# Issuing the products of two attention loops in column tiles of 32 and of 64

## The chip, the cores and the metric

The kernel runs on the eight cores of one Trainium2 chip. Each core computes 256 of the 2048 query rows and all that hangs on them, and there is no exchange between cores. The time is the device time of the slowest core in microseconds. TensorE (PE) multiplies, with its weight loads shown as PEld; VectorE is DVE, ScalarE ACT, GpSimd POOL, SyncE SP. A matmul holds up to 128 x 128 stationary values in the array, one output partition for each column of the array, and streams up to 512 moving columns past them; a tile of 32 or 64 columns uses a part of the array's width and writes 32 or 64 output partitions.

## The reference

```python
def reference(x, ctx_1024, g_xattn, g_ffn, ...):      # x 1x2048x256, ctx 1x1601x256
    x = x + tanh(g_xattn[0]) * L0_xattn(layernorm(x), ctx)     # 16 heads of 16, distance bias
    x = x + tanh(g_ffn[0])   * L0_ffn(layernorm(x))            # 256x256, block-quantised
    x = x + tanh(g_xattn[1]) * L1_xattn(layernorm(x), ctx, ctx)  # 16 heads of 64
    x = x + tanh(g_ffn[1])   * L1_ffn(layernorm(x))            # 8 experts, top 2
    return x

# both attentions
scores = einsum('bhqd,bhkd->bhqk', q, k) * scale (+ bias)
out = einsum('bhqk,bhkd->bhqd', softmax(scores), v)
```

## The kernel before

Each engine runs its own written-out program, held together by semaphores. The 1601 keys are cut into 13 tiles of 128 (the last has 65) for scores and values, and into four chunks of 401 or 400 columns for the maxima.

**First attention** (`attention(0)`, four iterations of four heads). Queries and keys are float16 in high and low parts stacked on 96 rows plus 13 rows for the position bias. An iteration has 26 units; a unit is one key tile for two heads. `score` makes the transposed scores of a unit, keys on the partitions, 512 columns (two heads of 256 queries), in one of two banks; ScalarE takes the exponential into one of eight slots of `PB` (L637); `weigh` multiplies values and exponentials (L1361, float32). A value block of a first-attention head is 32 columns wide, so the four heads' outputs stand in the four strips of 32 output partitions; two units after one another write all four. Between them PE makes for the next iteration the score chunks from which VectorE takes the row maxima (`chunk`, L1278 to L1289; the maximum is L871), and turns these maxima into rows (`turn_maxima`, L1303).

**Second attention** (`attention(1)`, eight iterations of two heads, 13 units each). Here `score` has two float16 products for each head, high and low (L1340, L1341), and a value block is 64 columns wide. In the full iterations PE also makes keys, values and queries for the iteration after next (`keys1`, `values1`, `queries1` through `split_product`, L1147 and L1224); the values' products stream only 128 columns each. Value products are taken in pairs of units, one pair in every second unit (`Layer.weighed`).

All of these are 128 array columns wide but the value products, the denominators of the second attention (L1375, 64) and `queries0` (96). The context in high and low float16 parts is `CTH` and `CTL`, `KP` the stacked keys of the first attention, `KAB` the three ring slots with keys of the second, each `CW` = 1604 columns wide. Around the loops stand the key products `keys0`, the transposes (`turn`), the feed-forward of the first layer, and at the end the experts.

## Time and profile before

| | us |
|---|---|
| median of 3 runs | 426.43 (425.75 to 427.33) |
| the profiled execution | 425.55 |
| its span on the slowest core | 423.6 |
| first attention's loop, core 5 | 24 to 141 |
| second attention's loop | 178 to 370 |
| experts and end | 370 to 424 |

The rows further down are of core 5, the slowest. Times of one instruction are from its start to its modelled end, and PE instructions overlap; for PE the distance from start to start says what one costs. All matmul rows name their shape as contraction rows * array columns, then the moving operand as rows x columns. A float32 product has two records. PE's granted clock is 0.99 of full over the span.

### The profile page before, as it was taken

Reading aid. Unit: us, or ns where it says so; the run is one execution under the profiler, and the core shown is the slowest. Engines: PE = TensorE matmul, PEld = TensorE weight load, DVE = VectorE, ACT = ScalarE, POOL = GpSimd, SP = SyncE. Lnnn points to the kernel's source line nnn. Section 1 sums busy time; section 2 is a strip of 40 time slices with the busy share of each in tenths; the row PEclk is TensorE's granted clock in tenths of the full one; section 3 lists DMA queues with packets and bytes.
Section 4 is the critical chain, followed back from the end, with each engine's and each line's share of the span. In section 5 each row is a group of like instructions: output and inputs, shape, how many; then the busy total and the mean of one; then the engine's idle time right before and its main releaser. Section 6 shows DMA issues by size and latency. Waiting matters only on the chain.

```text
span 423.6 us, 8737 instructions; the slowest of 8 cores (421.8 to 423.6 us)
## 1 busy us (share of the span) xinstructions
PE 399.6 (94%) x3422; PEld 256.2 (60%) x3422; DVE 315.9 (75%) x607; ACT 254.4 (60%) x477; POOL 162.1 (38%) x156
## 2 busy tenths in 40 slices
PE   5988999999999997899999999999999988999997
PEld 5566544444343775555675766757657544588886
DVE  4798798949755778877978889788797889566443
ACT  3664777575788346666756668575775556216442
POOL 1321210079900400458654655537555682000000
PEclk9899999999999999999999999999999999899999
DMA  7958930000000105102113121131111600000000
GB/s 182 207 107 215 271 105 2 2 1 3 2 2 0 40 2 137 42 2 74 31 36 101 39 60 43 40 100 40 51 50 40 171 29 2 2 0 2 2 2 26
DMA packets 14618, 23.93 MB, mean 56 GB/s; under 512 B 1211, under 2 KB 9788, under 8 KB 14564
## 3 DMA queue, kind: packets, MB, share of 16 engines
q1 hardware_dynamic: 14161, 23.09, 20.6%
q8 instruction: 27, 0.44, 0.4%
q10 hardware_dynamic: 416, 0.28, 0.3%
q14 instruction: 14, 0.11, 0.1%
HBM read 17.37 MB, written 0.26 MB: 42 GB/s over the span
## 4 chain that ended last, share of the span: by engine, by line
PE 75%; DVE 12%; ACT 5%; issue 4%; DMA 3%; SPq 0%; POOL 0%; ACTq 0%; DVEq 0%; POOLq 0%
PE bank L1147 24%; PE bank L1361 16%; PE bank L1340 6%; DVE MX L871 6%; PE bank L1341 5%; PE bank L1289 5%; PE bank L1332 3%; ACT PB L637 3%; PE bank L1282 3%; PE bank L1391 3%; DMA U<-ctx_t 2%; PE bank L1138 2%; PE bank L1224 1%; PE bank L1185 1%; PE bank L1326 1%
## 5 line engine op out<-in xcount | busy, mean ns | idle before, releaser
L871 DVE TENSOR_REDUCE MX<-bank 128x1 f32<-128x400 f32 (+1 forms) x256 | 133.3, 565 | 44.7 <-PE bank L1289 30.0
L637 ACT ACTIVATE PB<-bank 128x512 f32<-128x512 f32 (+1 forms) x208 | 120.6, 595 | 61.7 <-PE bank L1341 36.0
L509 POOL TENSOR_TENSOR ACC<-ACC,PB 128x512 f32<-128x512 f32 (+1 forms) x77 | 105.8, 1375 | 68.9 <-ACT PB L637 33.4
L1361 PE MATMUL bank<-PB,U 128*32 128x256 f32 (+2 forms) x520 | 48.0, 391 | 0.1
L1361 PE MATMUL bank<-PB,R 128*64 128x256 f32 (+1 forms) x312 | 43.4, 397 | 0.0
L1340 PE MATMUL bank<-QA,R 128*128 128x256 f16 (+1 forms) x156 | 38.9, 278 | 0.2 <-ACT PB L637 0.2
L1341 PE MATMUL bank<-QB,R 128*128 128x256 f16 (+1 forms) x156 | 38.4, 274 | 0.0
L1147 PE MATMUL bank<-W1H,CTL 128*128 128x128 f16 (+1 forms) x208 | 36.3, 219 | 0.0
L1147 PE MATMUL bank<-W1H,CTH 128*128 128x128 f16 (+1 forms) x208 | 36.3, 219 | 0.0
L1147 PE MATMUL bank<-W1L,CTH 128*128 128x128 f16 (+1 forms) x208 | 36.3, 219 | 0.0
L852 DVE SCALAR_TENSOR_TENSOR R<-bank,R 64x400 f16<-64x400 f32 (+1 forms) x48 | 27.6, 575 | 8.6 <-ACT R L571 7.3
L1282 PE MATMUL bank<-U 109*128 109x400 f16 (+2 forms) x128 | 32.6, 314 | 0.7 <-DVE MX L871 0.5
L1332 PE MATMUL bank<-U 109*128 109x512 f16 (+1 forms) x88 | 32.1, 386 | 0.4
L894 DVE RECIPROCAL REC<-bank 128x64 f32<-128x64 f32 x48 | 24.8, 537 | 10.1 <-PE bank L1371 8.9
L1289 PE MATMUL bank<-R,QA 128*128 128x401 f16 (+1 forms) x96 | 28.9, 335 | 2.5 <-DVE QA L863 1.0
L571 ACT ACTIVATE R<-bank 64x400 f16<-64x400 f32 (+1 forms) x48 | 24.0, 500 | 7.2 <-PE bank L1147 6.1
L1361 PEld LDWEIGHTS bank<-PB,R 128*64 128x64 f32 (+1 forms) x312 | 19.1, 138 | 15.0 <-issue 7.2
L748 ACT ACTIVATE PB<-bank 128x512 f32<-128x512 f32 (+1 forms) x32 | 17.0, 605 | 17.7 <-PE bank L1147 17.7
L1340 PEld LDWEIGHTS bank<-QA,R 128*128 128x128 f16 (+1 forms) x156 | 15.4, 99 | 18.7 <-issue 13.1
L1361 PEld LDWEIGHTS bank<-PB,U 128*32 128x32 f32 (+2 forms) x520 | 14.5, 113 | 19.8 <-issue 13.5
L588 ACT ACTIVATE R<-bank 128x512 f32<-128x512 f32 (+1 forms) x24 | 12.1, 514 | 20.8 <-PE bank L1147 20.8
L451 POOL TENSOR_SCALAR U<-ACC 96x512 f16<-96x512 f32 x6 | 3.8, 636 | 52.8 <-ACT ACC L530 52.8
(194 smaller groups left out, 801.3 us busy)
## 6 DMA issues: line engine op xcount, KB each, us to landing
S<-w SPq DMA_DIRECT2D x14, 512.0 KB, 5.5
R<-R SPq DMA_DIRECT2D x12, 200.1 KB, 3.0
U<-W1H SPq DMA_DIRECT2D x6, 200.1 KB, 4.2
U<-ctx_t SPq DMA_DIRECT2D x3, 400.0 KB, 9.2
R<-wk SPq DMA_DIRECT2D x1, 1024.0 KB, 9.2
R<-wv SPq DMA_DIRECT2D x1, 1024.0 KB, 11.7
WQ<-wq SPq DMA_DIRECT2D x1, 1024.0 KB, 14.4
WO<-wo SPq DMA_DIRECT2D x1, 1024.0 KB, 16.8
```

The costliest lines, as they stand in the source:

```text
L509: nc.gpsimd.tensor_tensor(out=ACC[0:kr, n % 2, :], in0=ACC[0:kr, n % 2, :], in1=PB[0:kr, s % PR, :], op=ALU.add).then_inc(p_added, 1)
L637: nc.scalar.activation(PB[0:kr, s % PR, :], SBANK[s % 2][0:kr, :], ACT.Exp, scale=L.scale).then_inc(exp_done[l], 1)
L852: nc.vector.scalar_tensor_tensor(out=KAB[s][rows, 1, j, c0:c0 + w], in0=bank[rows, 0:w], scalar=1 / WSCALE, in1=KAB[s][rows, 0, j, c0:c0 + ...
L871: nc.vector.tensor_reduce(MX[:, i, qt, ch:ch + 1], MBANK[l][c % len(MBANK[l])][:, 0:w], axis=AX.X, op=ALU.max).then_inc(mx_reduced[l], 1)
L894: nc.vector.reciprocal(REC[:, at], EBANK[:, at]).then_inc(rec_done[l], 1)
L1147: last = mm(o, lhs[x](k), rhs[y](k), start=i == 0, stop=i == len(steps) - 1)
L1282: last = mm(o[:, after:w], QP[0:TERMS, p, at], KP[0:TERMS, p, c0 + after:c0 + w], start=True, stop=True)
L1289: last = mm(o[:, 0:w], QA[:, s, at], KAB[s][:, 0, j, c0:c0 + w], start=True, stop=True)
L1332: last = mm(o[0:kr, :], KP[0:TERMS, p, kt], QP[0:TERMS, p, :], start=True, stop=True)
L1340: mm(o[0:kr, cols], KAB[r][:, 0, j, kt], QA[:, r, cols], start=True, stop=False)
L1341: last = mm(o[0:kr, cols], KAB[r][:, 1, j, kt], QB[:, r, cols], start=False, stop=True)
L1361: last = mm(OBANK[rows, 0:TC], v, PB[0:kr, s % PR, TC * j:TC * j + TC], start=t == 0, stop=t == KT - 1)
```

## The change

Every product of the loops is issued by a new helper `tiled(wide, ...)` in pieces of 32 (first attention) or 64 (second) array columns, each with the same moving operand, and with the semaphore on the last piece only. `keys0`, `turn`, the products of the first feed-forward, `keep_clock` and the experts stay 128 wide. Tiles of the last, shorter key tile are read at full width, so `CTH`, `CTL`, `KP` and `KAB` become 1664 columns wide and their padding is cleared: three fills on GpSimd near the start, one more for each ring slot. The load of the key rows, the last context chunk on ScalarE and VectorE, and PE's first chunk wait for them.

```diff
-CW = C + 3
+CW = KT * P
...
             load(QP[MAXROW:TERMS, :, :], a["query_rows"], qconst_loaded)
+            sp.wait_ge(pads, 3)
             load(KP[MAXROW:TERMS, :, 0:C], a["key_rows"], kconst_loaded)
...
+            for X_ in (CTH, CTL, KP):
+                nc.gpsimd.memset(X_[:, :, C:CW], 0.0).then_inc(pads, 1)
...
+                nc.gpsimd.memset(KAB[s][:, 0, :, C:CW], 0.0).then_inc(ring_cleared, 1)
...
+            def tiled(wide, o, lhs, rhs, rows=P, **flags):
+
+                for at in range(0, rows, wide):
+                    last = mm(o[at:at + wide], lhs[:, at:at + wide], rhs, **flags)
+                return last
...
-                    last = mm(o, lhs[x](k), rhs[y](k), start=i == 0, stop=i == len(steps) - 1)
+                    last = tiled(wide, o, lhs[x](k), rhs[y](k), rows, start=i == 0, stop=i == len(steps) - 1)
...
-                                     only=None if third is None else range(2 * third, 2 * third + 2))
+                                     only=None if third is None else range(2 * third, 2 * third + 2), wide=64 if p else 32)
...
-                    last = mm(o[:, after:w], QP[0:TERMS, p, at], KP[0:TERMS, p, c0 + after:c0 + w], start=True, stop=True)
+                    last = tiled(32, o[:, after:w], QP[0:TERMS, p, at], KP[0:TERMS, p, c0 + after:c0 + w], start=True, stop=True)
...
-                    last = mm(o[:, 0:w], QA[:, s, at], KAB[s][:, 0, j, c0:c0 + w], start=True, stop=True)
+                    last = tiled(64, o[:, 0:w], QA[:, s, at], KAB[s][:, 0, j, c0:c0 + w], start=True, stop=True)
...
-                        last = mm(o[0:kr, :], KP[0:TERMS, p, kt], QP[0:TERMS, p, :], start=True, stop=True)
+                        last = tiled(32, o[:, :], KP[0:TERMS, p, kt], QP[0:TERMS, p, :], rows, start=True, stop=True)
...
-                        mm(o[0:kr, cols], KAB[r][:, 0, j, kt], QA[:, r, cols], start=True, stop=False)
-                        last = mm(o[0:kr, cols], KAB[r][:, 1, j, kt], QB[:, r, cols], start=False, stop=True)
+                        tiled(64, o[:, cols], KAB[r][:, 0, j, kt], QA[:, r, cols], start=True, stop=False)
+                        last = tiled(64, o[:, cols], KAB[r][:, 1, j, kt], QB[:, r, cols], start=False, stop=True)
...
-                    last = mm(EBANK[:, 0:TC], SEL[:, :], OO[:, 0, :], start=True, stop=True)
+                    last = tiled(32, EBANK[:, 0:TC], SEL[:, :], OO[:, 0, :], start=True, stop=True)
...
-                    last = mm(o, OO[:, 1, P * i:P * i + P], WO0[:, n, :] if l == 0 else WO1[:, n, :], start=True, stop=True)
+                    last = tiled((32, 64)[l], o, OO[:, 1, P * i:P * i + P], (WO0, WO1)[l][:, n, :], start=True, stop=True)
```

`queries0`, `values0`, `queries1`, `turn_maxima` and the blocks of the bias are changed in the same way. `weigh` and the denominators of the second attention are as before.

PE in a full iteration of the second attention, around a visit to the value products (`bank<-PB,R`); the first number behind the names is the output partitions, which are the array columns. Before:

```order
L1340 MATMUL bank<-QA,R 128x256
L1341 MATMUL bank<-QB,R 128x256
L1340 MATMUL bank<-QA,R 128x256
L1341 MATMUL bank<-QB,R 128x256
L1375 MATMUL bank<-ACC,ONES 64x256 x2
L1289 MATMUL bank<-U,QA 128x400
L1361 MATMUL bank<-PB,R 64x256 x4
L1340 MATMUL bank<-QA,R 128x256
L1341 MATMUL bank<-QB,R 128x256
```

And after, where `L1146` is the helper and `L1375` the value product:

```order
L1146 MATMUL bank<-QA,R 64x256 x2
L1146 MATMUL bank<-QB,R 64x256 x2
L1146 MATMUL bank<-QA,R 64x256 x2
L1146 MATMUL bank<-QB,R 64x256 x2
L1389 MATMUL bank<-ACC,ONES 64x256 x2
L1146 MATMUL bank<-U,QA 64x400 x2
L1375 MATMUL bank<-PB,R 64x256 x4
L1146 MATMUL bank<-QA,R 64x256 x2
L1146 MATMUL bank<-QB,R 64x256 x2
```

The order is the same; each 128-wide row is two of 64, and the four changes of width in the piece are gone.

PE in the first attention, around a visit (`bank<-PB,U`). Before:

```order
L1332 MATMUL bank<-U 128x512
L1282 MATMUL bank<-U 128x400 x2
L1361 MATMUL bank<-PB,U 32x256 x4
L1332 MATMUL bank<-U 128x512
L1278 MATMUL bank<-U 128x128
L1279 MATMUL bank<-IDP,XTAB 128x128
```

After:

```order
L1146 MATMUL bank<-U 32x512 x4
L1146 MATMUL bank<-U 32x400 x8
L1375 MATMUL bank<-PB,U 32x256 x4
L1146 MATMUL bank<-U 32x512 x4
L1146 MATMUL bank<-U 32x128 x4
L1146 MATMUL bank<-IDP,XTAB 32x128 x4
```

Each product is four, also the short ones of 128 columns.

PE between the loops, where untiled work stands among tiled; after:

```order
L1146 MATMUL bank<-CTH,W1L 64x401 x2
L1170 MATMUL bank<-IDF,Y 128x128 x4
L1505 MATMUL bank<-FFB_ROW,ONES 128x256 x2
L1146 MATMUL bank<-CTH,W1H 64x400 x2
```

All of these were 128 wide before, so the piece had no change of width and has two now.

## Rows read from the trace of the kernel before

**Rows 1.** The page: span, and PE's busy time, share and instructions

```profile
span 423.6 us, 8737 instructions; the slowest of 8 cores (421.8 to 423.6 us)
PE 399.6 (94%) x3422; PEld 256.2 (60%) x3422; DVE 315.9 (75%) x607; ACT 254.4 (60%) x477; POOL 162.1 (38%) x156
```

**Rows 2.** Busy time by iteration: stretch, its length, engines, clock, DMA share, GB/s

```profile
66.00:92.00 26.00, 25.19 (x228) 11.74 (x226) 19.34 (x40) 17.99 (x34) 5.13 (x8) 1.00 0.01 2
...
118.50:140.80 22.30, 21.37 (x176) 8.71 (x174) 13.24 (x25) 17.79 (x35) 2.45 (x2) 1.00 0.07 17
...
248.30:275.20 26.90, 26.90 (x239) 17.90 (x238) 22.03 (x37) 17.90 (x35) 15.03 (x12) 1.00 0.21 56
...
328.90:349.10 20.20, 18.81 (x137) 10.32 (x134) 16.32 (x26) 11.68 (x20) 14.82 (x12) 1.00 0.39 105
349.10:370.00 20.90, 18.66 (x130) 10.38 (x130) 16.16 (x23) 9.52 (x17) 3.36 (x2) 0.92 0.00 1
```

**Rows 3.** Timeline of PE, second loop: start, length (us), line, operands

```profile
260.04 0.33 PE L1289 MATMUL bank<-R,QA 128*128 128x400 f16 x1
...
261.31 0.28 PE L1340 MATMUL bank<-QA,R 128*128 128x256 f16 x1
...
261.76 0.33 PE L1289 MATMUL bank<-R,QA 128*128 128x401 f16 x1
261.93 0.33 PE L1147 MATMUL bank<-CTH,W1H 128*128 128x400 f16 x1
```

**Rows 4.** Timeline of PE: first and last pair of that visit

```profile
260.30 0.44 PE L1361 MATMUL bank<-PB,R 128*64 128x256 f32 x2
...
261.00 0.39 PE L1361 MATMUL bank<-PB,R 128*64 128x256 f32 x2
```

**Rows 5.** Timeline of PE, a visit in the first loop

```profile
111.34 0.34 PE L1282 MATMUL bank<-U 109*128 109x400 f16 x1
111.61 0.64 PE L1361 MATMUL bank<-PB,U 128*32 128x256 f32 x8
...
111.85 0.40 PE L1361 MATMUL bank<-PB,U 128*32 128x256 f32 x4
112.19 0.60 PE L1332 MATMUL bank<-U 109*128 109x512 f16 x2
```

**Rows 6.** Timeline of PE: a change of number type; products of 128 columns

```profile
170.01 0.33 PE L1289 MATMUL bank<-R,QA 128*128 128x401 f16 x1
170.18 0.59 PE L1224 MATMUL bank<-YT,WQ 128*128 128x256 f32 x2
...
170.78 0.22 PE L1147 MATMUL bank<-W1H,CTH 128*128 128x128 f16 x1
170.84 0.22 PE L1147 MATMUL bank<-W1L,CTH 128*128 128x128 f16 x1
```

**Rows 7.** Waits, 42 to 140 us: who waited for whom, us in total, times, longest

```profile
PEld bank L1332 <- ACT PB L637: 16.7, 41, 0.6
...
PEld bank L1361 <- issue: 10.7, 37, 0.4
```

**Rows 8.** Weight loads by shape (count, busy us, mean ns, idle), and a timeline

```profile
L1147 PEld LDWEIGHTS bank<-W1H,CTH 128*128 128x128 f16 x192 | 18.8, 98 | 1.0
...
L1361 PEld LDWEIGHTS bank<-PB,R 128*64 128x64 f32 x288 | 17.8, 138 | 13.3 <-issue 5.9 <-ACT PB L637 1.4
...
L1147 PEld LDWEIGHTS bank<-W1H,CTH 128*65 128x65 f16 x16 | 1.8, 112 | 0.0
...
109.69 0.16 PEld L1361 LDWEIGHTS bank<-PB,U 128*32 128x32 f32 x8 [0.18 <-issue]
```

**Rows 9.** Timeline of PE: the first product of the first loop

```profile
23.96 0.22 PE L1278 MATMUL bank<-U 109*128 109x128 f16 x1 [1.69 <-DMA U<-W1H]
```

**Rows 10.** Timeline of PE: the router's products of 8 columns

```profile
379.02 0.45 PE L1147 MATMUL bank<-RTP,Z 128*128 128x8 f16 x12
```

**Rows 11.** Timeline of POOL at the start

```profile
11.49 1.30 POOL L426 TENSOR_TENSOR RS<-VE,ROOT 128x2 f32<-128x2 f32 x1 [8.66 <-DVE VE L768]
```

More of the change, by code:

```diff
@@ L689, in _ @@
                 act.wait_ge(ctx_loaded[i], 16)
+                if i == NCH - 1:
+                    act.wait_ge(pads, 1)
                 nc.scalar.activation(CTH[:, :, c0:c0 + w], CT[:, :, c0:c0 + w], ACT.Copy).then_inc(ctx_high, 1)
@@ L1138, in keep_clock, with split_product @@
                     mm(bank[:, 0:P], IDF[:, :], IDF[:, :], start=True, stop=True)
-            def split_product(o, lhs, rhs, parts=KC, only=None, low_last=False):
+            def split_product(o, lhs, rhs, parts=KC, only=None, low_last=False, wide=P, rows=P):
                 steps = [(k, x, y) for k in range(parts) for x, y in PARTS]
@@ L1184, in queries0 @@
                 for k in range(KC):
-                    last = mm(o, WQ0[:, k, cols], YT[:, k, :], start=k == 0, stop=k == KC - 1)
+                    last = tiled(32, o, WQ0[:, k, cols], YT[:, k, :], MAXROW, start=k == 0, stop=k == KC - 1)
                 last.then_inc(q0_mm, 1)
@@ L1196, in values0 @@
                     pe.wait_ge(v0_evac, t - 2)
-                split_product(v0_bank(t)[0:kr, 0:E], [lambda k, X_=X_: X_[:, k, t * P:t * P + kr] for X_ in (CTH, CTL)],
-                              [lambda k, W=W: W[:, 1, k, :] for W in (W0H, W0L)]).then_inc(v0_mm, 1)
+                split_product(v0_bank(t)[:, 0:E], [lambda k, X_=X_: X_[:, k, t * P:t * P + P] for X_ in (CTH, CTL)],
+                              [lambda k, W=W: W[:, 1, k, :] for W in (W0H, W0L)], rows=-(-kr // 32) * 32, wide=32).then_inc(v0_mm, 1)
             def keys1(p, c, third=None):
@@ L1216, in values1 @@
                     at = P * (t - VTILES[i][0])
-                    last = split_product(bank[0:kr, at:at + P], [lambda k, X_=X_: X_[:, k, t * P:t * P + kr] for X_ in (CTH, CTL)],
-                                         [lambda k, W=W: W[:, 1, k, cols] for W in (W1H, W1L)])
+                    last = split_product(bank[:, at:at + P], [lambda k, X_=X_: X_[:, k, t * P:t * P + P] for X_ in (CTH, CTL)],
+                                         [lambda k, W=W: W[:, 1, k, cols] for W in (W1H, W1L)], wide=64)
                     if t == VTILES[i][1] - 1:
@@ L1223, in queries1 @@
                 for k in range(KC) if half is None else (half,):
-                    last = mm(query_bank(p)[:, 0:TC], WQ1[:, k, p * P:p * P + P], YT[:, k, :], start=k == 0, stop=k == KC - 1)
+                    last = tiled(64, query_bank(p)[:, 0:TC], WQ1[:, k, p * P:p * P + P], YT[:, k, :], start=k == 0, stop=k == KC - 1)
                 if half in (None, KC - 1):
@@ L1302, in turn_maxima @@
                         at = TC * j + P * i
-                        last = mm(EBANK[:, at:at + P], MS[:, j, i, :], IDH[:, :], start=True, stop=True)
+                        last = tiled((32, 64)[l], EBANK[:, at:at + P], MS[:, j, i, :], IDH[:, :], 64, start=True, stop=True)
                 last.then_inc(m_turned[l], 1)
@@ L1309, in score @@
                 kr = keys(t)
-                kt = slice(t * P, t * P + kr)
+                kt, rows = slice(t * P, t * P + P), -(-kr // 32) * 32
                 if s >= 2:
@@ L1325, in score @@
                             own = block % NT == t
-                            last = mm(o[:, cols], KP[0:TERMS, p, kt], QP[0:TERMS, p, cols], start=True, stop=not own)
+                            last = tiled(32, o[:, cols], KP[0:TERMS, p, kt], QP[0:TERMS, p, cols], start=True, stop=not own)
                             if own:
-                                last = mm(o[:, cols], IDP[:, p, :], XTAB[:, t, j, :], start=False, stop=j > 0)
+                                last = tiled(32, o[:, cols], IDP[:, p, :], XTAB[:, t, j, :], start=False, stop=j > 0)
                             if own and j == 0:
-                                last = mm(o[:, cols], IDP[:, p, :], XTAB[:, t, 2, :], start=False, stop=True)
+                                last = tiled(32, o[:, cols], IDP[:, p, :], XTAB[:, t, 2, :], start=False, stop=True)
                     else:
-                        last = mm(o[0:kr, :], KP[0:TERMS, p, kt], QP[0:TERMS, p, :], start=True, stop=True)
+                        last = tiled(32, o[:, :], KP[0:TERMS, p, kt], QP[0:TERMS, p, :], rows, start=True, stop=True)
                 else:
```

19 lines of the change are left out of this document (11 added, 8 removed).

## The prediction

> **What bounds the kernel now.** I read the page's busy shares first: TensorE (PE) is busy 94% of the span, VectorE 75%, ScalarE 60% [rows 1]. Then I cut the span into the iterations of the two attention loops and read each engine's busy time there. In a full iteration of the second loop (five of eight are like this) PE is busy 26.90 of 26.90 us, VectorE 22.03, ScalarE 17.90 [rows 2]. Nothing but PE limits that stretch. In the first loop PE is busy 25.19 of 26.00 us, with VectorE at 19.34 and ScalarE at 17.99; in its last iteration it is 21.37 of 22.30 against ScalarE's 17.79 [rows 2].
>
> A busy PE need not be streaming, since an instruction's recorded duration includes its way through the array. So I looked at start times. Value products (`weigh`, L1361) are the only products in the loops whose output is 32 or 64 columns of the array wide, beside the denominators; all others are 128 wide. Before such a visit: the 400-column maximum chunk starts at 260.04; elsewhere such a chunk is followed after 0.17 us (261.76, 261.93) [rows 3]; here the first value product starts at 260.30, that is 0.26 later, so 0.09 us pass with nothing streaming. Its first pair is recorded with 0.44 us where the last has 0.39 [rows 4], which puts another 0.05 in front. On the way out the last pair starts at 261.00 [rows 4]; the visit holds four rounds, and four rounds from 260.35 with 261.00 as the fourth give 0.216 a round, so it has streamed at 261.22, and the score product starts at 261.31 [rows 3]: 0.09 more. A visit in the second loop costs 0.23 us of nothing. In the first loop: a 400-column product that starts at 111.34 has streamed after 0.17, at 111.51; the value products start at 111.61, their second round at 111.85, which is 0.24 later instead of 0.216; its last tile, 0.02 behind the first, has streamed at 112.09, and the score starts at 112.19 [rows 5]: 0.10, 0.02 and 0.10, together 0.22 us.
>
> Is it the width or the number type (value products are float32, their neighbours float16)? At 170.01 and 170.18 a 401-column float16 product is followed by a 128-wide float32 one after 0.17 us, as if it were float16 [rows 6]. So the type costs nothing and the width does. The Trainium skill, TensorEngine Tiling (Array Packing), Key Properties, says that changing the tiling mode drains the engine; by that rule the trace agrees.
>
> **The change part by part.** *Removed.* In the order of the built program the width changes 224 times before, 112 visits: 51 in the first loop, 61 in the second. After it, 19 times. First loop: 51 x 0.22 = 11.2 us. Second: 61 x 0.24 = 14.6 us (0.23 as read, plus 0.01 that a score product's record has too much after the change). Together 25.8 us of PE's time, which is the ceiling.
>
> What of it lies on the path: the five full iterations hold 43 of the 61 visits, 10.3 us. There PE goes from 26.9 to 24.8 us while VectorE needs 22.0, so PE still bounds; I keep 9.8. The other 18 visits stand in iterations where PE is not full (18.81 of 20.20 and 18.66 of 20.90 [rows 2]) and where other waits take up some of what is saved: half, 2.2 of 4.3. In the first loop PE waited for ScalarE's exponentials before a score product in 41 places, against 37 visits entered with only the change of width ("issue") before them [rows 7]; part of that wait was in the shadow of the change, and once it is gone the exponential is late next. ScalarE needs 1.2 us for two units there, and PE in units without chunks less than that. I keep two thirds, 7.5 of 11.2. Kept: 9.8 + 2.2 + 7.5 = 19.5 us.
>
> *Added, streaming.* Every 128-wide product becomes four of 32 or two of 64 that read the same moving columns. If they run side by side the stream takes no longer. In the first loop eight value products of 256 columns in four tiles take two rounds of 0.216 us, in the second eight in two tiles take four [rows 4, 5]: tiles do run side by side, each next one starting some 7 ns later (eight loads within 0.16 us [rows 8]). That is float32, at half the column rate of float16; two float16 tiles ask for no more columns a second than four float32 tiles do, which the rows show, while four float16 tiles ask for twice as many, which they don't. I take full overlap for both; the bounds for the first loop are nothing and a doubling (a rival, below).
>
> *Added, weight loads.* The 64-column float32 load takes 138 ns, the float16 one of 128 columns 98, the one of 65 columns 112 [rows 8]. Products of 128 moving columns follow one another every 0.056 us (170.78, 170.84) [rows 6], and PE keeps this pace with the 65-column loads too, since a load runs under the product before it. The Trainium skill (TensorE: Matmul & The Clock Gate, Weight-path perf modes) says that fast weight load needs the full 128 columns and so goes with this change. By that rule the 624 value-filling products of the second attention could only slow if a 64-column load outgrew 56 ns; the 65-column rows say that it does not, so I put nothing. If each lost 6 ns it would be 3.7 us, and that stays in the range.
>
> *Added, PE instructions.* 5850 matmuls in the program instead of 2882, and a float32 one is two records. In the first loop (24 to 141 us [rows 2, 9]) 2724 pairs of load and product then run in 117 us, 43 ns a pair; in the value-filling products 28 ns a pair. The fastest pace of many in a row in the trace is 56 ns a pair [rows 6], and it is set by the stream; bursts go faster: 7 ns a pair over eight [rows 8], and 25 ns over twelve with 8 moving columns (0.45 us less one product's way through the array, 0.17, by eleven [rows 10]). I take issue to be free, with the price in the rivals.
>
> *Added, changes of width at the seams* between tiled and untiled work: 19, at 0.10 to 0.14 us, some of them in waits (transposes, normalisation): 1.5 us on the path. *Added, lateness:* the semaphore is on the last tile, 20 ns behind the first of four. It counts where somebody waits for PE or PE restarts after a wait: about 45 such places in the first loop and a few in the second, 1.2 us.
>
> *Added around it:* padding of the context and key tiles to 1664 columns by three small fills on GpSimd, ahead of the key-row load, the last context chunk and the first row products. GpSimd is idle for 8.66 us at that time [rows 11], so they are hidden; what queues behind the load's wait on SyncE is three small loads needed 15 us later. A small fill more for each ring slot: GpSimd has the room.
>
> **Sum.** 19.5 - 1.5 - 1.2 = 16.8 us. The profiled execution took 425.55 (span 423.6 [rows 1]), the median of the runs is 426.43; from the first it gives 408.8, from the second 409.6. I take 409.
>
> **The rivals.** *Other engines take over more* (ScalarE in the first loop, VectorE in the second): 40% of 11.2, 70% of 10.3, a quarter of 4.3 kept, 12.8 - 2.7 = 10 us saved, 416. For it: the 41 waits. Against it: the full iterations have no idle PE time at all.
>
> *Each tile product has a floor.* If a start takes 0.025 us, as in the densest same-tile burst [rows 10], a 128-column product in four tiles takes 0.10 instead of 0.056; there are 192 of them in the first loop, 8.7 us, and sixteen of 145 columns, 0.6: 409 becomes 418. Against it stand the 7 ns between different tiles [rows 8]. The Trainium skill (TensorE: Matmul & The Clock Gate, "Wait — 56ns, not 53.3ns?") states this floor of about 25 ns from start to start however small the product.
>
> *PE is fed too slowly, and the kernel is slower.* Side-by-side tiles only help if loads and products arrive fast enough, for longer than a queue holds. It decides above 43 ns a pair in the first loop and above 28 ns in the value products of the second. At the 56 ns that is the fastest sustained pace shown, the first loop takes 2724 x 0.056 = 152 instead of 117 us and the 624 value products add 0.056 each, 35, of which a third may be made up between them: 426 + 35 + 23, less some 15 that the missing changes give back, 470; just past the point, some 430. Four float16 streams that don't fit side by side end in the same region: the first loop streams float16 for about 75 us (117 less 52 visits of 0.43 us, 11 of changes and some 8 of waits). The same page of the skill, same section, has about 62 ns of sequencer work for each matmul in one decode setting; by that figure the first loop alone would add 52 us.
>
> *The gap stays*, because it belongs to something else that sets the value products apart (their bank, their two operands): nothing gained, 1 to 3 us lost, 425 to 429.
>
> **How the numbers follow.** The forecast's own case, 404 to 413: 0.60. Other engines take over, 413 to 419: 0.15. Floor, about 418: 0.05. Gap stays: 0.05. Slower: 0.15. The lower end is the ceiling with seams, 426 - 25.8 + 1 = 401; the upper end takes in takeover and floor together with some slow loads, 421; outside lie 0.05 + 0.15. Below the half per cent that a measurement of this kernel can tell from no change (424.3): 0.80; within it 0.05; above 0.15.
>
> **What would show it.** Right: in the profile after, a score product follows the value products of a full iteration within 0.22 us of their last round, the full iteration shrinks from 26.8 to about 24.8 us, the first loop's from 26.0 to about 24, value-filling products still pace at 0.056 us in pairs 7 ns apart, and PE's wait for exponentials grows in the first loop. Wrong: 128-column products in four tiles at 0.10 us (floor); PE gaps inside products with nothing waited for (feeding); full iterations above 25.5 us with idle PE ended by VectorE or ScalarE (takeover).

## The result, and the profile after

The changed kernel takes 421.42 us (median of 4, 420.55 to 423.79) against 426.09 for the kernel before beside it: ratio 0.9896, 95% interval 0.9849 to 0.9942. The forecast was 409, its range 401 to 421: right that it is faster, but by 4.7 us where 17 were expected, and 0.4 us outside the range. In some executions of every kernel one die shows a lower granted clock and takes some per cent longer; the times given here are of the others.

The page of the changed kernel, the lines that answer to [rows 1], and its instruction queue, which was no part of the rows before (there it read `q8 instruction: 27, 0.44, 0.4%`):

```profile
span 419.4 us, 14881 instructions; the slowest of 8 cores (414.6 to 419.4 us)
PE 384.2 (92%) x6490; PEld 286.9 (68%) x6490; DVE 315.6 (75%) x607; ACT 253.9 (61%) x477; POOL 164.9 (39%) x162
...
q8 instruction: 51, 0.84, 0.8%
```

PE's busy time fell by 15.4 us, but the span by only 4.2: idle PE time has been made. The other pair of numbers to look at is loads and products: 2 x 6490 now, 2 x 3422 before, and the instruction packets of the DMA engines grew with them from 27 to 51, which is one packet of 16 KB for about 254 loads and products in both (2 x 6490 / 51, 2 x 3422 / 27).

The same iterations as in [rows 2] (stretch, its length, busy time and count of PE, PEld, DVE, ACT and POOL, clock, DMA share, GB/s), changed kernel, core 5:

```profile
45.70:76.00 30.30, 23.15 (x546) 14.39 (x534) 20.00 (x39) 17.91 (x33) 4.00 (x5) 0.94 0.37 115
76.00:101.00 25.00, 23.31 (x566) 13.41 (x566) 19.24 (x41) 17.89 (x35) 5.74 (x9) 1.00 0.02 4
101.00:124.70 23.70, 21.29 (x526) 11.18 (x526) 19.14 (x40) 16.54 (x30) 22.30 (x35) 1.00 0.01 3
124.70:145.00 20.30, 19.55 (x398) 9.87 (x398) 12.28 (x24) 17.86 (x35) 1.98 (x3) 1.00 0.01 2
201.40:227.60 26.20, 25.54 (x417) 21.86 (x415) 22.68 (x37) 17.77 (x36) 18.50 (x14) 1.00 0.20 58
227.60:252.90 25.30, 25.18 (x417) 21.10 (x415) 21.60 (x37) 17.70 (x34) 14.94 (x11) 1.00 0.21 60
```

From one iteration's first exponential to the next one's, the same way for both kernels, I get the table that the rest of the document works with (core 5; "gap" is last exponential of the first loop to first of the second, "rest" the last two iterations of the second loop):

| us | L0 it. 0 | 1 | 2 | 3 | gap | L1 start | five full | rest |
|---|---|---|---|---|---|---|---|---|
| before | 23.5 | 26.0 | 24.6 | 21.5 | 40.1 | 16.9 | 5 x 26.8 | 38.0 |
| after | **30.3** | 25.0 | 23.8 | 20.3 | 40.7 | 15.7 | 5 x 25.5 | 34.1 |

Everything in the loops is shorter but the first iteration, which is 6.8 us longer (3.9 on core 0: 27.4). There PE is busy 23.15 of 30.30 us. One entry needs care: the 38.0 of "rest" before holds some 1.6 us that core 5 lost to a lower clock (0.92 in the last stretch of [rows 2]). On the cores whose clock stayed at 1.00 there "rest" is 35.8 to 36.5, so the change takes some 2.3 us from it and not 3.9.

The timeline of PE in that iteration (start, length, line, operands, idle before and its releaser):

```profile
52.00 0.54 PE L1146 MATMUL bank<-U 109*32 109x512 f16 x6
52.22 0.38 PE L1375 MATMUL bank<-PB,U 128*32 128x256 f32 x1
57.05 0.42 PE L1375 MATMUL bank<-PB,U 128*32 128x256 f32 x4 [4.46 <-issue]
57.30 0.38 PE L1146 MATMUL bank<-U 109*32 109x512 f16 x1
```

"issue" means that no semaphore was waited for. The pause falls inside one visit, behind one value product of eight whose operands are all there. Another such stands at 46.8 us (1.91 us) and one at 39.9 (1.5); the other cores have theirs between 34 and 55, 0.4 to 3.6 us each, and cores 4 and 7 one more of 0.5 us at 74 and 75. The kernel before has none in these places. Behind the long one PE is slower too (windows of core 5):

```profile
52.60:57.00 4.40, 0.00 (x0) 0.00 (x0) 1.00 (x2) 1.06 (x3) 1.88 (x2) 1.00 0.91 334
57.00:61.00 4.00, 3.94 (x47) 2.24 (x50) 1.05 (x2) 1.84 (x4) 0.00 (x0) 0.57 0.07 23
61.00:64.00 3.00, 3.00 (x79) 2.13 (x74) 2.51 (x6) 1.61 (x3) 0.00 (x0) 1.00 0.00 0
```

After 4.4 us with nothing to do the granted clock of the next 4 us is 0.57 on average, most of it at the lower level (1.2 GHz), and then 1.00 again: that is some 1.7 us more. And the DMA share in the pause is 0.91, with 334 GB/s. The view of the DMA queues (queue, packets, MB, share of 16 engines), first for 47.4 to 54.6 us, then for 54.6 to 57.1:

```profile
q1 hardware_dynamic: 1423, 2.30, 97.8%
q14 instruction: 1, 0.01, 0.3%
```

```profile
q1 hardware_dynamic: 660, 0.67, 77.5%
q8 instruction: 1, 0.02, 2.4%
```

For 7 us the weight loads (`wk1`, `wv1`, `wo0`, `ffn_w`, `wq1`, `wo1`, all issued by SyncE in a row between 37 and 42 us) fill the DMA engines and no packet of queue 8 comes; one starts at 54.7, lands 0.96 us later, and PE goes on 1.35 us behind that. The pause at 46.8 ends in the same way behind a packet that starts at 46.4. So do all of them: the eight cores have 17 pauses of 0.98 us and more in this trace, and each ends 1.3 to 1.6 us after a packet of queue 8 has landed, with the DMA engines 0.89 or more busy with other traffic in the microsecond before that packet starts. The packets themselves take 0.9 us at best beside bulk loads as without them (0.91 at 46.4, 0.90 at 64.1); what is late is their start.

That gives **theory A**: PE's instructions are themselves fetched by the DMA engines; at 45 loads and products a microsecond (566 + 566 in 25.0 us above, against 228 + 226 in 26.0 before [rows 2]) PE uses up a packet in under 6 us, and when the next one queues behind bulk loads, PE stands still. **Rivals**: B, PE can't be fed so fast whatever the DMA engines do; C, the loads hurt in another way than by instructions, or it is only the stacked keys; D, the pauses belong to column tiles or narrow weight loads, not to the rate.

### The profile page after: what moved, and what is told of

Its sections match the earlier page's. It is cut to its first block, busy times and chain, and to the rows that moved or that the text cites. A ratio compares the mean times of both kernels' runs of the same rounds, so it can differ in the third digit from the quotient of the medians.

```text
span 419.4 us, 14881 instructions; the slowest of 8 cores (414.6 to 419.4 us)
## 1 busy us (share of the span) xinstructions
PE 384.2 (92%) x6490; PEld 286.9 (68%) x6490; DVE 315.6 (75%) x607; ACT 253.9 (61%) x477; POOL 164.9 (39%) x162
## 4 chain that ended last, share of the span: by engine, by line
PE 56%; DVE 28%; issue 7%; ACT 5%; DMA 2%; POOL 0%; SPq 0%; ACTq 0%; DVEq 0%; POOLq 0%
PE bank L1146 45%; DVE MX L879 11%; PE bank L1375 9%; DVE R L860 3%; DVE REC L902 3%; ACT PB L641 3%; DMA U<-ctx_t 2%; PE bank L1152 2%; DVE U L951 1%; DVE WQ L951 1%; DVE ACC L936 1%; DVE ACC L964 1%; DVE W1H L951 1%; DVE U L860 1%; ACT ACC L534 1%
## 5 line engine op out<-in xcount | busy, mean ns | idle before, releaser
L879 DVE TENSOR_REDUCE MX<-bank 128x1 f32<-128x400 f32 (+1 forms) x256 | 132.7, 563 | 42.8 <-PE bank L1146 42.0
L1146 PE MATMUL bank<-U 109*32 109x128 f16 (+4 forms) x1304 | 76.1, 304 | 10.0 <-issue 3.4
L1146 PEld LDWEIGHTS bank<-U 109*32 109x32 f16 x1304 | 35.5, 97 | 38.2 <-ACT PB L641 16.5
L1375 PE MATMUL bank<-PB,U 128*32 128x256 f32 (+2 forms) x520 | 50.7, 384 | 4.7 <-issue 4.5
L1375 PE MATMUL bank<-PB,R 128*64 128x256 f32 (+1 forms) x312 | 41.7, 380 | 0.0
L1146 PE MATMUL bank<-QA,R 128*64 128x256 f16 x312 | 39.7, 273 | 0.8 <-ACT PB L641 0.5
L1146 PE MATMUL bank<-QB,R 128*64 128x256 f16 x312 | 39.6, 272 | 0.0
L1146 PE MATMUL bank<-W1H,CTH 128*64 128x128 f16 x416 | 36.8, 219 | 0.0
L1146 PE MATMUL bank<-W1H,CTL 128*64 128x128 f16 x416 | 36.7, 219 | 0.0
L1146 PE MATMUL bank<-W1L,CTH 128*64 128x128 f16 x416 | 36.7, 219 | 0.0
L1146 PE MATMUL bank<-R,QA 128*64 128x401 f16 (+1 forms) x192 | 30.9, 338 | 2.5 <-DVE QA L871 1.1
L902 DVE RECIPROCAL REC<-bank 128x64 f32<-128x64 f32 x48 | 24.8, 537 | 9.7 <-PE bank L1146 8.6
L1375 PEld LDWEIGHTS bank<-PB,U 128*32 128x32 f32 (+2 forms) x520 | 22.6, 116 | 11.9 <-issue 5.5
L1375 PEld LDWEIGHTS bank<-PB,R 128*64 128x64 f32 (+1 forms) x312 | 23.9, 137 | 5.4 <-ACT PB L641 0.3
L1146 PEld LDWEIGHTS bank<-W1H,CTH 128*64 128x64 f16 x416 | 24.9, 110 | 1.2 <-issue 0.8
```

The lines of the kernel that those rows point to most:

```text
L879: nc.vector.tensor_reduce(MX[:, i, qt, ch:ch + 1], MBANK[l][c % len(MBANK[l])][:, 0:w], axis=AX.X, op=ALU.max).then_inc(mx_reduced[l], 1)
L902: nc.vector.reciprocal(REC[:, at], EBANK[:, at]).then_inc(rec_done[l], 1)
L1146: last = mm(o[at:at + wide], lhs[:, at:at + wide], rhs, **flags)
L1375: last = mm(OBANK[rows, 0:TC], v, PB[0:kr, s % PR, TC * j:TC * j + TC], start=t == 0, stop=t == KT - 1)
```

## The experiments

**1 and 2. Spread the loads, in both kernels.** The same edit on SyncE, ahead of the loads that follow the stacking:

```
             for n in range(1, L0.iters):
+                if n > 1:
+                    sp.wait_ge(scored[0], 2 * n - 2)
                 stack(n, slice(0, C), stacked[n])
+            sp.wait_ge(scored[0], 6)     # wk1; wv1 at 9, wo0 and ffn_w at 14, wq1 at 24, wo1 at 34
```

> The changed kernel with one edit on SyncE: the loads that stand behind the key stacking of the first loop (two stacks, wk1, wv1, wo0, ffn_w, wq1, wo1) are issued one by one during the first two iterations instead of all at about 40 us; each still lands ahead of its first use. Theory A (TensorE's instructions, twice as many now, are fetched through the same DMA engines, and the fetches come late while bulk loads fill them): the pauses of TensorE with nothing waited for in 34 to 57 us (8 us on core 5, 5 on core 0) and the half clock behind the last shrink to under 2 us, the first iteration goes from 30.3 to about 24 us, the time from 421.4 to 414 to 417. Rival B (TensorE's instructions cannot come faster whatever the DMA engines do): the pauses stay, 421. Rival C (something that the stacked keys or VectorE cause): the pauses move with the stacks, the total stays within 1 us.

> The kernel before with the same later loads: the control. Theory A: it had no such pauses, so it gains nothing, 425.5 to 427. A gain of 3 us or more would mean that the later loads help in another way (memory ports, other engines) and that the first of this pair says nothing about instruction fetch.

Changed kernel with it: 415.64 us, ratio to the kernel before 0.974 (0.9717 to 0.9763). Kernel before with it: 426.62, ratio 1.0002 (0.9982 to 1.0021). The same edit gives 5.8 us to the one and nothing to the other: B falls, and later loads as such are no gain. Iteration 0 takes 22.3 us (core 5) and 23.0 (core 0). But iteration 1 takes 26.4 us on core 5 and 26.7 on core 0 instead of 25.0 and 24.7; the timeline of core 0 shows a new pause there:

```profile
71.39 0.62 PE L1382 MATMUL bank<-PB,U 128*32 128x256 f32 x7
73.81 0.38 PE L1382 MATMUL bank<-PB,U 128*32 128x256 f32 x1 [1.80 <-issue]
```

It stands behind the densest burst of tile products, the opening of iteration 1 (72 loads and products a microsecond over 5 us), and the packet that ends it started with `wq1` (unit 24) in flight. On core 4 the last bulk packet had landed 1.1 us before the late packet started.

**3, 4 and 5. Where the tiles are.** A flag in `tiled`; while it is false, products are 128 wide. It is false until the first loop has ended (3), until iteration 0 has ended (4), or from the end of the first loop on (5):

```
+            tiling = [False]
             def tiled(wide, o, lhs, rhs, rows=P, **flags):
+                wide = wide if tiling[0] else P
```

> The changed kernel with 128-wide products until the end of the first loop, tiled products from the filling behind it on: only the second attention is changed. Theory A, with the trace of the changed kernel: the second loop keeps its gain of about 9.7 us, the first loop is as before, no pauses: 416 to 418, faster than the full change. Rival (the second loop's gain depends on the first loop's changed widths, or the pauses are no loss): 421 or more.

> The changed kernel with 128-wide products up to the end of iteration 0 of the first loop, tiled from iteration 1 on, when the bulk loads are done. Theory A: no pauses, first iteration as before (23.5 us), iterations 1 to 3 keep their 3.3 us, second loop its 9.7: 412 to 414. Rival B (tiled products outrun the instruction stream anywhere): pauses appear in iterations 1 to 3, 417 to 421.

> The changed kernel with tiled products up to the end of the first loop and 128-wide ones behind it: the first attention alone is changed. From the runs so far: the second attention alone gave 418.2 against 427.0 (8.8 us), iterations 1 to 3 of the first loop 3.3 us, and the full change 421.4. Theory A: the pauses of 34 to 57 us are in it and outweigh what the first loop gains: 427 to 432, no gain or a loss. Rival (the two halves add up otherwise, the first loop's change is a gain by itself): 422 to 425.

Measured: the second attention alone 417.50 (ratio 0.9794, 0.9769 to 0.9818); tiled from iteration 1 on, 414.58 and 415.06 (0.9721, 0.970 to 0.9742); the first attention alone 430.51 (1.0088, 1.0065 to 1.0111), a **loss** of some 4 us. Half of the change gives more than all of it, and the version that leaves only iteration 0 and what is ahead of it alone gives most. Its iterations: 23.5, 24.6 to 25.4, 23.8, 20.3. From 45 us to the end of the first loop the eight cores have two pauses over 0.4 us, of 0.67 (core 2) and 0.56 (core 7), both at 70 us, behind the burst that opens iteration 1 and with no bulk load in flight: at 66 loads and products a microsecond the stream of instructions is at its limit by itself.

**6. The bulk loads outside the first loop**: `wk1` at unit 7, `wv1` 11, `wo0` and `ffn_w` 15, and

```
+            sp.wait_ge(scored[0], L0.iters * L0.units)
             load(WQ1[:, :, :], a["wq1"]..., wq1_loaded)
```

> The changed kernel with the loads further apart than in the spread version: wk1, wv1, wo0 and ffn_w one by one in iteration 0, wq1 and wo1 only after the last score product of the first loop (some 140 us; wq1 is needed at about 164). In the spread version (415.6 us) the pauses of 34 to 57 us had gone, and a new one of 1.0 to 2.0 us stood at 70 to 72 us, behind the densest burst of tile products (the opening of iteration 1) while wq1 was in flight; an instruction packet began 0.2 us before that pause and it ended 1.1 us after the packet had landed. Theory A: the pause at 72 shrinks to the 0.3 us that it has in the version that starts in iteration one, iteration 1 goes from 26.5 to about 25.0 us, the time to 413 to 415. Rival B (the burst outruns the stream by itself): the pause stays at 1 to 2 us, 415 to 416.

417.32 us (0.9782, 0.9766 to 0.9798): slower than either case that I expected. Iteration 1 did what theory A says: 25.0 us (25.0 to 25.4 on the eight cores), the pause at 72 down to 0.5 or less. But the pause moved to where the loads had gone: 2.4 us at 142.2 on core 0, 1.8 and 1.1 at 143 and 149 on core 5, 3.6 at 143.4 on core 7; and cores 3, 4 and 6 have one of 1.3 to 2.4 us at 60 to 61, where a packet comes late behind bulk traffic. I had taken the stretch between the loops for harmless; it is full of tiled products too (57 loads and products a microsecond ahead of the pause).

**7. Four times the products, no tile.** The kernel before, chunk and score products of the first loop cut along the moving columns:

```
+            def quarters(o, lhs, rhs, **flags):     # four products, each a quarter of rhs's columns
-                    last = mm(o[:, after:w], ...)
+                    last = quarters(o[:, after:w], ...)
```

> The kernel before, all products 128 wide, but the maximum chunks and the score products of the first loop (t from 2 on) cut into four along the moving columns (100 or 128 each): about as many TensorE instructions as the changed kernel, no column tile. Theory A (it is the number of instructions): pauses of 1 us and more with nothing waited for at 34 to 57 us, as in the changed kernel; the cut itself costs about 0.05 us for each of some 130 products (four starts at 0.056 instead of 0.17 to 0.22), 6 us or less, so 430 to 438 us. Rival D (the pauses belong to column tiles or to 32-column weight loads): no pauses, 427 to 433, the iterations longer by the same amount each.

429.12 us (1.0063, 1.004 to 1.0087), no pauses. As it is, this speaks for D; but it ran at 25 to 31 loads and products a microsecond, not at 45, so it tells only that this rate is not enough.

**8 and 9. Put the traffic somewhere else.** `wq1` and `wo1` loaded four times, from unit 42 on, in both kernels:

```
+            sp.wait_ge(scored[0], 42)
+            for again in range(4):     # each load waits for the one before of its kind
+                load(WQ1[:, :, :], ..., wq1_loaded)
+                load(WO1[:, :, :], ..., wo_loaded[1])
```

> The changed kernel, with wq1 and wo1 loaded four times over (8 MB, always one in flight behind the other) from unit 42 of the first loop on, some 90 to 120 us, a stretch that ran without pauses. Theory A: pauses of TensorE with nothing waited for appear there, 5 to 12 us in sum, while those at 40 to 57 shrink a little since wq1 and wo1 are gone from there; the time 425 to 433. Rival B or C (bulk loads don't matter, or only the stacks do): no pauses there, 417 to 421.

> The kernel before with the same 8 MB from unit 42 on. Theory A: its instruction packets are 12 to 16 us apart instead of 4 to 8, the stream keeps ahead or nearly so: 426 to 429, pauses of under 1 us. If it slows by as much as the changed kernel, the extra traffic costs in another way (ports, memory) and not through the instruction rate.

The changed kernel: 423.68 (422.13 to 426.29; ratio 0.9914, 0.9889 to 0.9938). That is 2.3 us over the changed kernel and under the 425 to 433 that I expected; the pauses came, 5.8 us in sum on core 0, but in part in place of those at 40 to 57 us. Core 0, without a pause in this stretch in the changed kernel, now shows:

```profile
101.53 0.23 PE L1152 MATMUL bank<-IDP,XTAB 128*32 128x128 f16 x2 [3.11 <-issue]
```

and two more, 0.6 and 2.1 us, at 108 and 115; iteration 2 goes from 23.8 to 30.5 us (28.3 on core 5, 27.7 to 30.5 on all eight). The kernel before with the same 8 MB: 426.36, ratio 0.9997 (0.9983 to 1.0011), and no pause in this stretch. So the pauses go where bulk traffic goes, and only in the kernel with the dense instructions.

**10. Instructions that do no work**: waits on a long-set semaphore ahead of each product, in the kernel before. The program calls `wait_ge` eight times, which leaves some four instructions of two waits each.

> The kernel before, no column tile, all products as they were, with instructions put on TensorE's queue that do no work: ahead of each product up to the end of the first loop four waits on a semaphore that has long been set. The kernel before issues 15 to 18 loads and products a microsecond in the first 116 us, the changed one 46, the quartered version 25 to 31 (that one had no pauses, so it did not reach the point, or the cause is another); with the waits it is about 47 instructions a microsecond. Theory A (the number of instructions): pauses of 1 us and more with nothing waited for at 34 to 57 us and the packets of instructions 5 to 8 us apart; 432 to 450, part of it the waits' own time. Rival D (the pauses belong to column tiles or narrow weight loads): no such pauses; each product may be a little later, evenly in all iterations.

691.3 us, and uninformative on A and D. 3484 such instructions added 265 us, 0.076 us each, with what the lower clock costs in it (0.85 over the span); fewer loads and products came in a microsecond than in the kernel before, and most packets lasted 15 to 23 us.

**11. Two tiles of 64 in the first attention.** The expectation says that the second attention is 128 wide; as built it stayed in tiles of 64.

```
-                wide = wide if tiling[0] else P
+                wide = max(wide, 64) if tiling[0] else wide
```

> The changed kernel with two tiles of 64 in place of four of 32 in the first attention, and the second attention 128 wide: column tiles, but some 30 loads and products a microsecond instead of 46. Theory A: no pauses at 34 to 57 us (the quartered version ran at that rate without). Rival D (column tiles as such): pauses. And a second question: value products stay 32 wide, so the width still changes at each visit; if a change between 64 and 32 costs what 128 to 32 does (0.22 us a visit), the iterations are as before (23.5, 26.0, 24.6) and the time 426 to 428; if only untiled to tiled costs, the first loop gains as in the version from iteration one, 421 to 424.

428.73 us (1.0051, 1.0031 to 1.0071), 11 us over experiment 3, which has the same second attention. No pauses, at 24 to 27 loads and products a microsecond with the DMA engines 0.9 busy: tiles as such don't bring pauses at this rate, and again it is not 45. The second question has a clear answer. Timeline of core 0, a score product in tiles of 64, eight value products of 32, the next score product:

```profile
101.56 0.41 PE L1150 MATMUL bank<-U 109*64 109x512 f16 x2
101.89 0.64 PE L1379 MATMUL bank<-PB,U 128*32 128x256 f32 x8
102.46 1.05 PE L1150 MATMUL bank<-U 109*64 109x512 f16 x3
```

512 columns stream in 0.22 us, and 0.33 pass (0.11 of nothing); two rounds of value products stream in 0.43 and the last tile starts 0.02 behind the first, and 0.57 pass (0.12). A change from 64 to 32 costs what one from 128 to 32 costs. And the 96-wide query products became 64 + 32, one behind the other with a change between: 2.27 us where one piece takes 1.03. There are eight such, 9.9 of the 11 us: iterations 0 and 1 are 2.8 and 2.6 us longer than in experiment 3 and the loop starts some 5 us later.

```profile
90.42 2.27 PE L1150 MATMUL bank<-YT,R 128*64 128x256 f32 x8
```

**12. Loads later than in 1**: `wq1` at unit 32, `wo1` at 40.

> The spread version with wq1 issued at unit 32 and wo1 at unit 40 of the first loop instead of 24 and 34, so that neither is in flight in the opening of iteration 1, the densest burst of tile products, nor in the stretch between the loops (where they cost pauses of 1 to 3.6 us). Theory A: the pause at 72 us shrinks to 0.3, iteration 1 takes 25.0 us: 413 to 415. Rival: the pause comes wherever a load of 1 MB stands in the first loop: 415 to 417.

415.86 (0.9761, 0.9719 to 0.9804), no different from experiment 1 as a time, since pauses of 0.2 to 1.6 us remain at 35 and 61 us; but the pause at 70 is at most 0.3 us on seven cores (0.7 on core 3, no bulk load in flight) and iteration 1 at 25.0.

**13. Rate without tiles.** The kernel before with 16 products of 8 columns, 128 wide, ahead of each chunk (iterations 0 and 1) and each score product (iteration 0), into the bank that the next product overwrites:

```
+            def small_products(o, n):
+                for _ in range(n):
+                    mm(o[:, 0:8], IDH[:, :], IDH[:, 0:8], start=True, stop=True)
```

> The kernel before, no column tile, with 16 products of 8 moving columns, 128 wide, ahead of each maximum chunk of iterations 0 and 1 and each score product of iteration 0, into a bank that the next product overwrites: more loads and products a microsecond (some 40 to 50 instead of 18 between 28 and 67 us), at about 0.025 us of TensorE's time for each, 1440 of them, 36 us. Theory A (the rate of instructions, whatever they are): pauses of 1 us and more with nothing waited for between 34 and 75 us, ended some 1 us after an instruction packet has landed, and packets 5 to 8 us apart. Rival D (column tiles or 32-column loads cause them): no such pauses, only the 36 us.

481.86 us, 55 more than the kernel before and not 36. The small products do cost 0.025 us each (on core 1 sixteen of them take from 50.09 to 50.49 us), 36 in all; the rest goes with the clock. Core 7, whose mean granted clock over the span is 0.981, takes 463.1 us, core 4 with 0.928 takes 478.9. What counts is the trace ahead of that: the granted clock is 1.00 on every core from 16 to 51 us. Core 1, 28 to 45 us by the view of windows (DMA share 0.89), and the pause that follows in the timeline of PE:

```profile
28.00:45.00 17.00, 17.00 (x384) 15.07 (x382) 10.42 (x19) 4.21 (x11) 1.76 (x2) 1.00 0.89 208
```

```profile
52.38 0.88 PE L1185 MATMUL bank<-YT,R 128*96 128x256 f32 x2
55.65 1.17 PE L1185 MATMUL bank<-YT,R 128*96 128x256 f32 x2 [2.39 <-issue]
```

It stands on each of the eight cores, inside the same four records that belong together, 1.3 to 2.4 us long, at 51 to 54 us, at (384 + 382) / 17 = 45 loads and products a microsecond and with DMA engines full, and each ends 1.2 to 1.5 us after an instruction packet has landed; none has one later, at 49 a microsecond (75 to 90 us) but without bulk loads. (Core 3 has one more before it, 1.1 us at 47.6.) None of the products that were added is a column tile, and none of 32 or 64 columns has run by then (the first value product of core 1 is at 71.3 us): D falls. C falls too, as the kernel before, with the same loads and keys, has no pause until its instructions are made denser.

**14. The better version.** 128 wide until the first loop begins, tiled from there, loads at units 6, 12, 20, 32, 40:

> 128-wide products until the first loop begins (about 44 us), tiled from its first unit on, and the bulk loads spread over iterations 0 and 1 (wk1 at unit 6, wv1 12, wo0 and ffn_w 20, wq1 32, wo1 40). Theory A: nearly no pauses left (the spread versions had them at 35 to 43 and 60 us); iteration 0 takes 22.3 to 23.0 us instead of 23.5, the rest as in the version from iteration one (414.6 to 415.1): 413.5 to 414.8. Rival: a load in flight behind each stretch of iteration 0 brings its own pause: 415 to 417.

414.58 us (0.9741, 0.970 to 0.9781), as expected, and pauses over 0.4 us gone but for one of 0.5 on core 4 (at 94.5, no bulk load in flight). Its iterations on core 5:

```profile
43.00:65.40 22.40, 21.02 (x550) 12.89 (x537) 19.62 (x39) 17.61 (x33) 3.98 (x5) 1.00 0.66 187
65.40:90.00 24.60, 22.96 (x566) 13.40 (x566) 19.23 (x41) 17.91 (x35) 5.74 (x9) 1.00 0.28 89
90.00:113.70 23.70, 21.27 (x526) 11.32 (x526) 19.14 (x40) 16.55 (x30) 22.30 (x35) 1.00 0.01 3
113.70:134.30 20.60, 19.79 (x398) 10.09 (x398) 12.34 (x24) 17.93 (x36) 2.01 (x3) 1.00 0.01 2
```

Iteration 0 has the 23.15 of PE's busy time above down to 21.02, with a DMA share of 0.66 and no pause. It is no faster than experiment 4 within the intervals, and both beat the kernel before by some 11 us.

**15. VectorE's bursts.** Experiment 4 with the first loop's plan `[2, 2, 2, 1, 1, 1, 1, 1, 1, 2, 2, 1, 1, 2, 2, 2, 1, 2, 2, 2, 1]`:

> The version that is tiled from iteration one on, with another plan of the maximum chunks in the first loop: ones instead of twos in five places, so that chunks come at a more even pace and one unit later at the end. In iteration 2 (92 to 118 us) the wait of TensorE for VectorE's maxima has grown from 1.2 us before to 2.3, that for ScalarE's exponentials is 2.3 in both. Theory E (in the first loop VectorE's bursts took over a part of what the width changes gave back): 0.5 to 1.5 us faster than the 414.6 to 415.1 of the version it is made from. Rival F (the exponentials end last anyway, or the later end of the plan delays the turned maxima): the same within 0.5 us, or slower.

415.30 (0.9738, 0.9709 to 0.9767): no gain, iterations 1 and 2 at 25.3 to 26.0 and 24.2 instead of 24.6 to 25.4 and 23.8. By the view of waits for iteration 2 (core 5), PE's loads wait 4.3 us for maxima instead of 3.7 and 2.9 for exponentials instead of 3.5, and the wait for the turned maxima grows from 0.3 to 0.8. Theory E, that a flatter plan gets it back, falls; that other engines are late next in the first loop stands as read.

## Why the prediction was wrong, step by step

- **The failed step** is "Added, PE instructions ... I take issue to be free". I asked how fast PE can start products that it has, 7 and 25 ns a pair in short bursts, and never how the instructions get to it. The rival "PE is fed too slowly" named the right place with a chance of 0.15, but priced it as a pace over the whole loop (430 to 470); it is a few stops, and all of 1 us and more have bulk loads in flight at them or just ahead. The sign that the prediction named for it, PE gaps inside products with nothing waited for, is the one that came. Its size: 421.4 for the full change against 414.6 for experiment 14, 6.8 us, more than half of what the rest gains.
- **What bounds the kernel; the width is what costs**: right. A visit in the second loop is no longer set apart. The last filling products, the eight value products and the next score products of a full iteration:

```profile
242.29 0.22 PE L1146 MATMUL bank<-W1L,CTH 128*64 128x128 f16 x2
242.34 0.22 PE L1146 MATMUL bank<-W1H,CTL 128*64 128x128 f16 x2
242.40 1.03 PE L1375 MATMUL bank<-PB,U 128*64 128x256 f32 x8
243.27 0.28 PE L1146 MATMUL bank<-QA,U 128*64 128x256 f16 x2
```

  0.06 from a product of 128 columns to the first value product, and four rounds of 0.217 from 242.40 end at 243.27, where the score product starts: 0.00 of nothing on both sides, 0.23 before. The rival "the gap stays" is out.
- **Streaming, weight loads, the floor of a tile product**: right. The `x2` rows above, products of 128 columns in two tiles, start 0.05 to 0.06 apart as the untiled ones do in [rows 6]. Loads of 64 float16 columns take 110 ns instead of 98 and cost nothing:

```profile
L1146 PEld LDWEIGHTS bank<-W1H,CTH 128*64 128x64 f16 x416 | 24.9, 110 | 1.2 <-issue 0.8
```

  Four float16 tiles side by side, which no row before showed, hold in the first loop (experiment 14, core 6):

```profile
66.70 0.29 PE L1157 MATMUL bank<-XTAB,IDP 128*32 128x128 f16 x8
66.82 0.28 PE L1157 MATMUL bank<-U 109*32 109x128 f16 x8
...
69.81 0.39 PE L1157 MATMUL bank<-U 109*32 109x512 f16 x4
70.03 0.60 PE L1157 MATMUL bank<-OO,SEL 128*32 128x256 f32 x8
```

  Two products of 128 columns in four tiles each take 0.12 us, 0.06 a product and not the 0.10 of the rival with a floor, and one of 512 columns in four tiles takes 0.22.
- **Kept in the second loop, 12.0 us** (9.8 + 2.2): mis-sized. The five full iterations give 6.3 us and not 9.8; the first and the last two give 1.2 and some 2.3 (with the lower clock of the kernel before left out), 3.5 and not 2.2. Of these 9.8, experiment 3, which changes nothing else, loses 0.3 in the gap and 0.3 at the end, and gives 8.8 us of time (a ratio of 0.9794). Four of the full iterations take 25.4 us and not 24.8: of the 2.0 us taken away, 0.6 came back as short waits. Over these four, in the view of waits (core 5, 227.6 to 329 us):

```profile
PEld bank L1146 <- DVE MX L879: 1.7, 4, 0.4
PEld bank L1146 <- DVE OO L909: 1.2, 4, 0.3
```

  They are waits for VectorE's maxima and normalised outputs, which the changes of width had covered, though VectorE is busy only 21.6 of 25.3 us. The first of the five takes 26.2. An average share said that PE alone bounds; the last wait of each visit decides.
- **Kept in the first loop, 7.5 of 11.2 us**: mis-sized. Iterations 1 to 3 give 1.0, 0.8 and 1.2 us (1.4 for iteration 1 where it has no pause, 24.6 in experiment 14), iteration 0 without pauses 1.1: 4.1 to 4.5, some 40%. What took the rest is waits for other engines. In iterations 1 to 3 on core 5, PE streams nothing for 13.8 us before and 10.5 after (counted from start to start, less 0.056 us for 128 float16 columns, 0.17 for 400, 0.22 for 512 and for 256 of float32). Before, 10.1 of it stand where the width changes or inside a visit; after, 0.2, but 5.8 end with an exponential and 3.3 with a maximum, where such waits apart from changes of width were 2.1 and 1.6. The weight loads' waits show the same for the maxima. Kernel before, 42 to 140 us, beside [rows 7]:

```profile
PEld bank L1326 <- ACT PB L637: 5.0, 8, 0.8
...
PEld bank L1361 <- ACT PB L637: 3.6, 11, 0.6
PEld bank L1282 <- DVE MX L871: 2.6, 7, 0.8
...
PEld bank L1278 <- DVE MX L871: 0.8, 2, 0.4
```

  The changed kernel, 42 to 145 us, where the helper has all of these on one line:

```profile
PEld bank L1146 <- ACT PB L641: 16.5, 35, 0.9
...
PEld bank L1146 <- DVE MX L879: 6.4, 15, 1.2
```

  Loads wait 6.4 us for maxima instead of 3.4. For exponentials they wait 16.5 instead of 25.3 (16.7 + 5.0 + 3.6), but a load's wait runs under the product before it; it is the waits that PE itself no longer covers that grew, from 2.1 to 5.8. The prediction named this one ("the exponential is late next") and took a third for it; it was some 60%. The rival "other engines take over" was right for this loop (40% kept), if not for the total.
- **Seams and lateness, 2.7 us**: not measured one by one; the gap between the loops grew by 0.5 us. **The pads**: at most some 1 us, which the runs don't resolve. The first loop starts at 42.7 to 44.7 us before and 42.8 to 45.7 after (median of the cores 43.0 and 44.5, pauses included); with the pads but 128-wide products until there (experiments 3 and 4) the median is 43.9 and 44.1.
- **The sum again**, with the measured sizes: 8.8 (second) + 4.1 to 4.5 (first) less about 1 that the first loop starts later is 12 us, 414 to 415, where experiments 4 and 14 are; the pauses and the lower clock behind some of them take 6.8 of it.

## What to carry to other kernels

Splitting a product into column tiles multiplies the instruction stream; count loads and products a microsecond before and after, and look at whether bulk loads are in flight where it is densest. Here 24 to 31 a microsecond ran freely beside full DMA engines and 45 to 64 did not; without bulk loads 45 to 49 ran freely, and bursts of 66 to 72 had pauses of 0.3 to 0.7 us. A load that isn't needed for 50 us is best issued when PE's stream is thin; moving it cost the kernel before nothing (experiment 2). What a removed gap is worth is what remains after the next-latest wait: here 60% in a loop with PE at 100%, 40% in one with PE at 97%.

## What the runs showed that I had not expected

- PE's instructions come in packets of 16 KB, one for some 254 loads and products, over the same 16 DMA engines as data; when one is late PE stops in the middle of a group of products, up to 4.5 us, and goes on 1.2 to 1.6 us after the packet has landed. At every pause of over 1 us in these runs bulk loads were in flight, or had been within the 6 us before the late packet started. Why the packet starts late, in which queue it stands behind the loads, no run shows.
- After a stop the granted clock can fall to the lower level, and the length of the stop doesn't tell whether. In the changed kernel the clock of the next 4 us is 0.57 behind the 4.46 us of core 5, 0.57 behind 2.0 us on core 6 (52.1) and 0.58 behind 1.9 us on core 7 (46.0); it stays 1.00 behind 1.9 us on core 5 (46.8) and behind 2.6 us on core 0 (51.7).
- A change between tiles of 64 and of 32 costs the same 0.11 us as one between 128 and 32: of the changes seen only equal widths are free, and cutting the 96-column products into 64 + 32 took 2.27 us instead of 1.03.
- A wait instruction on a semaphore that is long set is not free for PE: 0.076 us each in experiment 10, the lower clock included.
